# A graph kernel in fp32: another order of sums in the attention passes, edge features by pairs of groups, and three moved waits

## What was changed

Five parts of the program change; the arithmetic stays the same.

1. In a pass, PE takes unit 7 before the sums by destination, and the four sums follow one another. ACT takes `leaky(i, 7)` before the four `keep_window`.
2. POOL waits for the end of DVE's seam chain (`seam_ready`) before it adds the bias, adds four tiles, waits for `den_ready`, and then adds and divides the other six tiles in turn.
3. Edge features of layer 1 are split, transposed and copied by pairs of groups (NQ = 88 pairs) with four buffers in place of two; PE projects four tiles ahead, and the sums and their additions come a pair later.
4. DVE no longer waits for the copies into `acc2` before its first `project_rows`; the wait stands before the first `add_window`. Edge features 4 and 5 are fetched ahead of the last two table stores.
5. In the last layer norm the shift of a group of tiles comes behind the statistics of the next, and DVE's rows wait for all three shifts.

```diff
 # ACT, a pass
                     leaky(i, 6)
+                    leaky(i, 7)
                 if i > 1:
                     for j in range(LANES):
                         keep_window(i - 2, j)
                 if more:
                     stage_rows(i + 1, 1)
-                if z:
-                    leaky(i, 7)
...
 # PE, a pass
                     sums_of_rows(i, 6)
-                if i:
-                    sum_by_dst(i - 1, 0)
-                    sum_by_dst(i - 1, 1)
-                if z:
                     sums_of_rows(i, 7)
                 if i:
-                    sum_by_dst(i - 1, 2)
-                    sum_by_dst(i - 1, 3)
+                    for j in range(LANES):
+                        sum_by_dst(i - 1, j)
...
 # POOL, the seam
             pool.wait_ge(S["x_in"], 4 * 16)
-            for t in range(NT):
+            pool.wait_ge(S["seam_ready"], 1)
+
+            def add_bias(t):
                 g.tensor_tensor(x_sb[:, t, :], x_sb[:, t, :], gb_bc[:], ALU.add).then_inc(S["xg_ready"], 1)
+
+            for t in range(EARLY):
+                add_bias(t)
             pool.wait_ge(S["den_ready"], 1)
             for t in range(EARLY, NT):
+                add_bias(t)
                 ws = slice(2 * t, 2 * t + 2)
...
 # DVE, the edges of layer 1
-            for G in range(NG):
-                project_rows(2 * G)
-                if G and G + 2 < NG:
-                    edge_rest(G + 2)
-                project_rows(2 * G + 1)
-                if G + 2 < NG:
-                    window_onehot(G + 2)
-                if G >= 2:
-                    add_window(G - 2)
+            for q in range(NQ):
+                project_rows(4 * q)
+                if q >= 2:
+                    add_window(2 * q - 4)
+                project_rows(4 * q + 1)
+                if q + 3 < NQ:
+                    edge_rest(q + 3)
+                project_rows(4 * q + 2)
+                if q >= 2:
+                    add_window(2 * q - 3)
+                window_onehots(q)
+                project_rows(4 * q + 3)
...
 # PE, the edges of layer 1
-            for G in range(NG):
-                if G + 2 < NG:
-                    edge_T(G + 2)
-                for t in range(2 * G + 2, min(2 * G + 4, T)):
-                    edge_project(t)
-                for t in range(2 * G, 2 * G + 2):
-                    sum_messages(t)
+            edge_T(2)
+            for q in range(NQ + 1):
+                more = q + 1 < NQ
+                if more:
+                    edge_project(4 * q + 4)
+                if more:
+                    edge_project(4 * q + 5)
+                if q:
+                    sum_messages(2 * q - 2)
+                if more:
+                    edge_project(4 * q + 6)
+                    edge_project(4 * q + 7)
+                if q:
+                    sum_messages(2 * q - 1)
+                if q + 3 < NQ:
+                    edge_T(q + 3)
...
 # DVE, the end
+            last_stats(0)
+            last_stats(1)
+            last_shift(0)
+            last_stats(2)
+            last_shift(1)
+            last_shift(2)
+            dve.wait_ge(S["norm_ready"], 3)
```

More of the change, by code:

```diff
@@ L410, in _ @@
             sp.wait_ge(S["u_ready"], NT)
-            for G in range(4, NG):
+            for G in range(6, NG):
                 edge_features(G)
@@ L680, in _ @@
                     stage_rows(i + 1, 1)
-                if z:
-                    leaky(i, 7)
-                if more:
                     stage_rows(i + 1, 2)
@@ L1212, in _ @@
             edge_rest(1)
-            for t in range(NT - 2, NT):
-                layer1_rows(t, t + 1)
+            layer1_rows(NT - 2, NT - 1)
+            edge_rest(2)
+            layer1_rows(NT - 1, NT)
             for j in range(4):
                 dve.wait_ge(x2_stored[j], len(range(j, NT, 4)) * 16)
-            window_onehot(0)
-            window_onehot(1)
-            edge_rest(2)
-            dve.wait_ge(S["acc2_in"], 12 * 16)
             def project_rows(t):
@@ L1290, in _, with last_stats @@
                 feature_stats(t)
-            for k in range(3):
+            def last_stats(k):
                 ts = range(4 * k, min(NT, 4 * k + 4))
@@ L1587, in _, with edge_T @@
                     m.then_inc(S["f2_mm"], 1)
-            def edge_T(G):
-                pe.wait_ge(S["ea_split"], G + 1)
-                need(pe, S["ea_ready"], G)
-                for k in range(2):
-                    at = k * P
-                    m = tm.transpose(ps[:, 6, at:at + P].bitcast(FR), ea_hl[:, G % 2, k, :], ident_r[:])
+            def edge_T(Q):
+                pe.wait_ge(S["ea_split"], Q + 1)
+                need(pe, S["ea_ready"], Q)
+                for k in range(4):
+                    m = tm.transpose(ps[:, 6, k * P:(k + 1) * P].bitcast(FR), ea_hl[:, Q % 4, k, :], ident_r[:])
```

110 lines of the change are left out of this document (64 added, 46 removed).

## What the kernel has to compute

```python
def layer0(x, edge_index):
    h = layer_norm(x)
    xl, xr = h @ Wl, h @ Wr
    e = einsum(leaky_relu(xl[src] + xr[dst]), att)          # per edge and head
    alpha = softmax of e over the edges of each dst
    x = x + segment_sum(alpha * xl[src], dst) + gat_bias
    return x + gelu(layer_norm(x) @ W1 + b1) @ W2 + b2

def layer1(x, edge_attr):
    msg = relu(x[src] + edge_attr @ W_e + b_e)
    h = (1 + eps) * x + segment_sum(msg, dst)
    h = silu(bn(h @ W1 + b1))
    return silu(bn(h @ W2 + b2))

x = layernorm(x + layer0(x)); x = layernorm(x + layer1(x))
```

## Baseline

| what | value |
| --- | --- |
| median of 3 runs | 1653.01 us (1650.7 to 1654.25) |
| the profiled execution | 1650.2 us |
| its span, first to last instruction | 1648.3 us |
| mean granted TensorE clock | 0.969 of full speed |
| attention passes, first to last sum by destination | 157.5 to 703.7 us of the span |
| feed-forward layer | 743.9 to 1027 us |
| edges of layer 1, first to last addition | 1041 to 1484 us |
| last statement of PE | 1634 us |

### Profiler output for the unedited kernel

How to read it: one execution, slowest core, us unless ns; L and a number is a source line. 1 busy time by engine, 2 the same in 40 slices (tenths; PEclk the granted TensorE clock), 3 DMA queues, 4 the chain that set the end, 5 groups by cost and what they waited for, 6 DMA issues and landing times.

```text
span 1648.3 us, 31430 instructions
## 1 busy us (share of the span) xinstructions
PE 1515.9 (92%) x9848; PEld 908.8 (55%) x9848; DVE 1033.6 (63%) x2044; ACT 826.9 (50%) x1803; POOL 801.1 (49%) x778
## 2 busy tenths in 40 slices
PE   4986999999999999969999999799999999999995
PEld 2444776677767767634444465455555555555553
DVE  4433888888888878883100033678888888883215
ACT  1314777667767767623201001566767767763312
POOL 3106777777777767450000000677777777760000
PEclk9987999999999999979999999899999999999997
DMA  9637777777777767451000004788888888870001
GB/s 312 203 92 224 218 215 214 203 224 219 205 221 228 216 199 211 140 202 64 0 1 0 0 0 121 231 245 260 249 249 248 238 236 238 236 221 1 0 0 62
DMA packets 153011, 273.86 MB, mean 166 GB/s; under 512 B 66106, under 2 KB 93138, under 8 KB 152144
## 3 DMA queue, kind: packets, MB, share of 16 engines
q0 software_dynamic: 56864, 188.89, 38.7%
q1 hardware_dynamic: 95632, 82.49, 17.2%
q10 hardware_dynamic: 352, 0.48, 0.1%
HBM read 255.55 MB, written 18.92 MB: 167 GB/s over the span
## 4 chain that ended last, share of the span: by engine, by line
PE 67%; DMA 16%; DVE 9%; issue 4%; POOL 2%; ACT 1%; SPq 1%; DVEq 0%; POOLq 0%; ACTq 0%
DMA rows<-x_tab,src_idx 11%; PE ps L1471 10%; PE ps L1569 8%; PE ps L1585 7%; PE ps L1437 5%; PE ps L1418 5%; PE ps L1604 5%; PE ps L1614 5%; PE ps L1426 4%; PE ps L1672 4%; PE ps L1652 4%; DVE gat L1072 3%; PE ps L1405 3%; PE ps L1594 2%; DVE rows L1224 1%
## 5 line engine op out<-in xcount | busy, mean ns | idle before, releaser
L509 POOL DMA_INDIRECT gat<-xl_tab,src_idx x352 | 410.3, 1166 | 221.0 <-issue 84.6
L548 POOL DMA_INDIRECT rows<-x_tab,src_idx x352 | 335.2, 952 | 114.4 <-issue 55.8
L1224 DVE TENSOR_TENSOR rows<-rows,ps 128x512 f32<-128x512 f32 x352 | 241.2, 685 | 83.8 <-DMA rows<-x_tab,src_idx 59.0
L741 ACT ACTIVATE rows<-rows 128x512 f32<-128x512 f32 x352 | 222.4, 632 | 115.3 <-DVE rows L1224 113.5
L627 ACT ACTIVATE zr<-ps 128x512 f32<-128x512 f32 x352 | 204.7, 594 | 101.3 <-PE ps L1426 100.8
L1072 DVE TENSOR_TENSOR gat<-gat 128x1024 f32<-128x1024 f32 x176 | 203.8, 1220 | 43.0 <-ACT gat L637 41.1
L1614 PE MATMUL ps<-rows,onehot 128*64 128x256 f32 x1408 | 197.8, 397 | 14.1 <-ACT rows L741 8.3
L1418 PE MATMUL ps<-ident_r,gat_r 128*128 128x128 f32 x1408 | 173.6, 246 | 22.9 <-DMA gat<-xl_tab,src_idx 22.7
L1471 PE MATMUL ps<-gat,onehot 128*64 128x260 f32 x1408 | 183.0, 395 | 10.8 <-DVE gat L1072 10.8
L1418 PEld LDWEIGHTS ps<-ident_r,gat_r 128*128 128x128 f32 x1408 | 148.7, 144 | 52.5 <-issue 42.4
L1426 PE MATMUL ps<-ot,xr_now 128*128 128x256 f32 x704 | 167.8, 320 | 0.0
(11 more groups left out here) (282 smaller groups left out, 2081.4 us busy)
## 6 DMA issues: line engine op xcount, KB each, us to landing
rel_all<-rel_tab SPq DMA_DIRECT2D x176, 128.0 KB
ea_g<-ea_pad SPq DMA_DIRECT2D x176, 64.0 KB
ea_pad<-in_edge_attr_dram SPq DMA_DIRECT2D x1, 10000.0 KB, 34.2
gat<-xl_tab,src_idx POOLq DMA_INDIRECT x352, 4.1
rows<-x_tab,src_idx POOLq DMA_INDIRECT x352, 3.9
W_sb<-in_L_gnn_W_dram SPq DMA_DIRECT2D x4, 1024.0 KB, 13.4
W_sb<-in_L_gnn_W_dram SPq DMA_DIRECT2D x16, 256.0 KB, 4.9
pen<-pen_tab SPq DMA_DIRECT2D x176, 8.0 KB
```

The costliest lines, as they stand in the source:

```text
L509: g.indirect_dma_start(out=gat[:, ring_of(i, u), :], out_offset=None, in_=xl_tab[:, :], in_offset=bass.IndirectOffsetOnAxis(ap=src_idx[:, ...
L548: g.indirect_dma_start(out=rows2[:, t % RING, :], out_offset=None, in_=x2_tab[:, :], in_offset=bass.IndirectOffsetOnAxis(ap=src_idx[:, t:t ...
L741: a.activation(rows2[:, t % RING, :], rows2[:, t % RING, :], ACT.Relu).then_inc(S["m2_ready"], 1)
L1224: v.tensor_tensor(rows2[:, t % RING, :], rows2[:, t % RING, :], ps[:, pr_bank[t % 4], :], ALU.add).then_inc(S["t_ready"], 1)
```

## Timing with the edit

The edit saved 1.2% of the run time.

The changed kernel took 1634.42 us (median of 4 runs, 1632.11 to 1635.38), the kernel before 1653.63 us in the 4 runs beside it. The ratio is 0.9876, with a 95% interval of 0.9843 to 0.9908: 20.5 us faster, by 15 to 26. The forecast was 1634. The profiled execution of the changed kernel took 1635.4 us, its span 1632.9.

The account below looks back on a forecast made before the run. Bounds: mostly PE in the passes, POOL's gather issue in layer 1's edges, DVE's chain in the seam. 14.2 + 3.7 + 0.3 + 0.3 = 18.5 us off 1653.0 gave 1634.5, say 1634; range 1621 to 1649.

Parts of the forecast that it names:

- Passes, 14.2 us off: Attention passes: moving unit 7 ahead removes PE's wait for DVE's first weighing, 0.33 us in each of 43 passes.
- The sum of the chain: One pass: four weighings 4.63, to the loads 0.05, last sum 1.03, scores to next weighing 6.47; 12.18 us, 0.40 less.
- Seam, 3.7 us off: Seam: 6.5 us gained by POOL's later additions, less 2.8 given back behind `den_ready`.
- `den_ready` comes 6 to 7 us earlier: Seam: DVE's chain, no longer beside POOL's additions, ends about 6.7 us earlier; 6.5 taken for `den_ready`.
- I take the upper bound: Behind `den_ready`: DVE's four normalized rows beside POOL are each stretched by 0.83 us, 3.3 us in all.
- The rule of the Trainium skill: Seam: DVE and POOL share a locked port pair; each normalized row waits a whole POOL instruction, leaving 2.0 us gained.
- Edges, 0.3 us off: Layer 1's edges: POOL's floor stays; only its wait for `acc2` at the seventh gather goes, 0.3 us.
- all three idle already: nothing there shortens the stage: Layer 1's edges: PE, DVE and ACT do the same sums in fewer instructions, but all idle, so no gain.
- The slack of 1.2 us: Layer 1's edges: spare time left before POOL waits for a tile's addition, given under 2.06 us of DVE work.
- the slower rival: Layer 1's edges: DVE's tiles come late and POOL waits; no gain from 0.21 us a pair, 1661 at 0.3; 9%.
- End, 0.3 us off: Last layer norm: two roots leave DVE's path, up to 2 us, but later first shift and crowded stores leave 0.3.

Follow-up runs that it names:

- m_in: The changed kernel with DVE's one-hots of a later pass (0.60 us) moved between the weighing's third and fourth instruction: 1654.48 us.
- p1_passes: The kernel before with part 1 alone (order of PE's and ACT's work in a pass): 1638.3 us, ratio 0.99.
- e125q: Parts 1, 2 and 5 on the kernel before, plus POOL kept still while DVE writes the normalized rows of tiles 0 to 3: 1629.95 us.
- e125: The changed kernel without parts 3 and 4, so parts 1, 2 and 5 with the old edges: 1629.52 us.
- e125s3: e125 with PE taking the second half of the scores ahead of the last lane's sum in a pass: 1668.98 us.
- wt_a: e125q with the weights a step earlier in a pass (ACT's exponentials behind the third unit, PE's transposes before the scores' first half): 1643.35 us.
- wt_b: wt_a with ACT also copying the weights out ahead of its fifth unit: 1642.78 us.

## Afterwards

### Why the prediction was right, point by point

- **Passes, 14.2 us off (10.8 to 17.2).** Right in mechanism, and in size. The sum of the chain, 4.63 + 0.05 + 1.03 + 6.47 = 12.18, is measured as 4.63 + 0.12 + 1.06 + 6.45 = 12.26; the value taken between the bounds, 0.33 a pass, came out as 0.32. That it came so close is luck: the prediction went below its chain's 0.40 for what the moved unit might cost elsewhere, while the chain was 0.08 short mostly because the last lane's loads begin 0.12 behind the weighing, not 0.05. PE's wait moved to lanes 2 and 3, ACT's copies cost DVE 0.23 at L1098, and the 0.96 us of idle time before the weighing hid it. m_in shows that the fourth weighing ends the wait. Part 1 alone gave 16.5 us (13.6 to 19.7). By rows, the five executions with the new order as it stands have passes of 532.3 us in the mean, the five with the old one 548.7: 16.4, of which 43 x 0.32 = 13.8 are the steady pass. The rest is in passes that differ from it. Counted from weighing to weighing, they add 4.4 us to 43 median passes in the five executions of the old order and 1.9 in those of the new. The longest stops of the old order, 1.5 to 3.6 us in the passes near 305 and 585 us of each execution, hold a wait of PE for a gather of 1.2 to 1.9 us; the new order's longest is 0.8 to 2.7. The prediction had no term for that, and why the stops got shorter is not shown.
- **Seam, 3.7 us off (2.5 to 7).** The size was right, 3.8 by rows and 6.0 (3.6 to 8.3) by time, but by luck: its steps were off and cancelled. The step "`den_ready` comes 6 to 7 us earlier" was read from the shortest old seam of four, and held against that one (6.3); against the mean of the four it comes 8.8 us earlier, counted from the seam's first row. The step "I take the upper bound" for the normalized rows was nearly right: they take 4.78 us, 2.87 more, where 3.3 was taken. But in this execution the root's instruction alone took 0.95 more (1.12 in place of 0.17; 0.21 to 1.24 in the six of the new seam), where 0.3 was set aside for all the tiny ones. And a term is missing: the first feed-forward unit takes 5.4 to 6.1 us in the six executions of the new seam, and 3.67 in three of the four of the old one (5.29 in p1_passes). In all, 5.0 us were given back where the prediction had 2.8.
- The rule of the Trainium skill, "SBUF — State Buffer", section "Who interferes with whom", by which each of the four rows stands for a whole instruction of POOL (1.32 us), agrees on who is stretched, and the instruction that reads PSUM (L1172) is not, with 1.36 us as before. But the stretch was 0.72 us a row: the row with 0.83 was the better price.
- **Edges, 0.3 us off (0 to 5).** Most likely wrong in sign, and outside its bounds: 2.0 us slower by time (from 1.2 faster to 5.3 slower, so time alone does not settle the sign), 2.3 by rows, of which the 1.1 of the tail are clear. The failing step is "all three idle already: nothing there shortens the stage": what matters is what lengthens it. Sums and additions that come a pair later leave four additions behind the last projection, where three stood: 0.83 us. And pairs make DVE's instructions longer (the split of a pair takes 0.42 us, that of a group took 0.28), and some gathers issued beside them take up to 1.2 us, 1.1 us in all (seen side by side, not tested by itself). No row had excluded a loss, so zero was no bound. The slack of 1.2 us did hold: POOL's gaps between gathers add up to 109 to 112 us in the new order and 108 to 113 in the old, so it did not wait 0.2 us a pair, and the slower rival did not come.
- **End, 0.3 us off (0 to 2).** Measured 1.3, inside the bounds. From the last transposes to DVE's rows 8.0 us pass in place of 10.4, and 1.1 of these 2.4 are given back behind them, where the ten stores crowd: SP issues until 1629.94, 2.5 us behind the end of DVE's rows at 1627.40; before, it was 0.5 us.
- **The sum.** By rows 16.4 + 3.8 - 2.3 + 1.3 = 19.2, forecast 18.5, measured 20.5 by ratio and 19.2 by medians. The total was better than its parts.

The fastest versions are the changed kernel with the edges as before, with the quiet seam (e125q, 1629.95 us) or without it (e125, 1629.52). The times hold them level; by rows the quiet seam is 4.3 us ahead.

### What to carry to other kernels

Read the stretch that an edit touches in more than one execution where a race of engines decides it: an overlap that depends on when a transfer lands can be 3 us off in the one that was profiled. When a wait is taken out, work out what ends next, as m_in, e125s3 and wt_a had to: here the next bound, POOL's issuing, lay a quarter of a microsecond a pass away, and the edits that reached past it (e125s3, wt_a, wt_b) made PE wait for gathers and lost. Work that is put off by a pair stands at the end of the stage, where nothing hides it, even where all the engines that get lighter were idle.
